# Half-precision value chunks with a scale of their own, evenly spread sums, and half-precision fillers

## The diff under test

Chunks 20 to 23 become split chunks in images 1 to 3. Their taps are scaled by a power of two of their own (found from the value taps in the setup), and the eviction of the value side scales back. ScalarE's sums of the next image follow the evictions as 2, 1, 1, 2, 1, 1, ... in place of 1, 2, 1, 2, ...; chunk 23 is followed by the last sum, where it was chunk 21. The fillers multiply a half-precision view of the identity's first 64 columns, twice as many as before.

```diff
-        SPLIT = (2, 4, 5, 7, 8, 10, 11, 13, 14, 16, 17, 19)
-        SPLIT_RUNS = (slice(2, 18, 3), slice(4, 20, 3))
+        SPLIT = (2, 4, 5, 7, 8, 10, 11, 13, 14, 16, 17, 19, 20, 21, 22, 23)
+        SPLIT_RUNS = (slice(2, 18, 3), slice(4, 20, 3), slice(20, 24))
...
             def keep_warm(bank, count):
-                for _ in range(count):
-                    mm(ps[:, bank, 0:P], ident[:], ident[:], start=True, stop=True)
+                half = ident[:, 0:P // 2].bitcast(f16)
+                for _ in range(2 * count):
+                    mm(ps[:, bank, 0:P], half, half, start=True, stop=True)
...
-                    act.activation(V[:, :, 3 * QK:], V[:, :, 3 * QK:], ACT.Copy, scale=col(QINV, P)).then_inc(s_vscaled, 1)
+                    act.activation(V[:, :, 3 * QK:], V[:, :, 3 * QK:], ACT.Copy, scale=col(VKS, P)).then_inc(s_vscaled, 1)
...
-                                       ps[:, bank:bank + 2, 0:3 * H], ACT.Copy).then_inc(s_qd, 1)
+                                       ps[:, bank:bank + 2, 0:3 * H], ACT.Copy, scale=col(VUN, P)).then_inc(s_qd, 1)
...
                 for n in range(DK):
-                    k2, i = divmod(n, 2)
                     evict(n)
-                    for j in ((0,) if i == 0 else (1, 2)):
-                        c = k2 * 3 + j
-                        if c < AT:
-                            next_sums(c, j, b * (11 if j < 2 else 10) + k2 + 1, c == 0)
+                    for c in range(n + -(-n // 3), n + 1 + n // 3 + 1):
+                        next_sums(c, c % 3, b * (11 if c % 3 < 2 else 10) + c // 3 + 1, c == 0)
...
+            link(setup, v.tensor_reduce(tapsum[:, 0:KC], rawdw[:, 3 * QK:3 * CO, :].rearrange("p (c m) d -> p c (m d)", m=3), AX.X,
+                                        ALU.add, apply_absolute_value=True))
+            link(setup, v.tensor_reduce(col(VTMAX, P), tapsum[:, 0:KC], AX.X, ALU.max))
...
+            link(setup, v.tensor_scalar(col(VTMAX, P), col(VTMAX, P), 1e-20, None, ALU.max))
+            link(setup, v.tensor_scalar(col(VTMAX, P).bitcast(i32), col(VTMAX, P).bitcast(i32), 0x7F800000, None, ALU.bitwise_and))
+            link(setup, v.reciprocal(col(VKS, P), col(VTMAX, P)))
+            link(setup, v.tensor_scalar(col(VKS, P), col(VKS, P), 2.0 ** 7, None, ALU.mult))
+            link(setup, v.tensor_scalar(col(VUN, P), col(VTMAX, P), col(QINV, P), 2.0 ** -7, ALU.mult, ALU.mult))
```

More of the change, by code:

```diff
@@ L267, in build_program @@
         QSC, QINV = 26, 30
+        VTMAX, VKS, VUN = BMAX, WMAX, QSC
         MEANX, VARX, SAX, SBIX, MG2 = 23, 24, 27, 28, 29
@@ L359, in build_program @@
         NLOADS = 13
-        N_BOUND, N_RES, N_QKS, N_AMAX, N_WSC = 6, 9, 23, 28, 31
-        N_QKV = N_WSC + len(OSCS) + 3
+        N_BOUND, N_RES, N_QKS, N_AMAX, N_WSC = 6, 9, 25, 30, 33
+        N_QKV = N_WSC + len(OSCS) + 8
         N_COPIES = 4
```

## The computation

```python
x = x + L0(gn(x))      # group norm, layer norm, 1x1 convolutions to q (96), k and v (24 each),
                       # depthwise 3x3 of q, k, v; channel attention over l2-normed q and k; 1x1 projection
x = x + L1(gn(x))      # 1x1, 3x3, 5x5 and dilated 3x3 convolutions, concatenated, 1x1 convolution

def _dwconv3x3(x, w):  # the part where most of the change acts
    return lax.conv_general_dilated(x, w, (1, 1), 'SAME', feature_group_count=C)
```

## The kernel as it stood

| | |
|---|---|
| median of 3 executions | 1664.78 us (1664.5 to 1666.73) |
| profiled execution, its own time | 1664.77 us |
| span of the profile | 1663.0 us |
| TensorE matmul busy | 1605.5 us, 97% |
| VectorE busy | 1456.9 us, 88% |
| ScalarE busy | 1040.2 us, 63% |
| GpSimd busy | 655.7 us, 39% |
| chain that ended last | TensorE 80%, VectorE 9%, issue 6% |
| depthwise, float32 chunks (L869) | 248.7 us busy, 2160 matmuls |
| depthwise, split chunks (L874) | 120.2 us busy, 1944 matmuls |
| fillers (L813) | 63.2 us busy, 392 matmuls |

### One profiled run, no edit

One profiled execution on the slowest core, in us unless ns is written; L12 is line 12 of the kernel. 1 busy time (PEld: TensorE's weight loads), 2 busy tenths in 40 slices (PEclk: granted clock), 3 DMA queues, 4 the chain that ended last, 5 costly groups with the idle time before them and its releaser, 6 DMA issues.

```text
span 1663.0 us, 38439 instructions
## 1 busy us (share of the span) xinstructions
PE 1605.5 (97%) x13933; PEld 1524.3 (92%) x13933; DVE 1456.9 (88%) x1949; ACT 1040.2 (63%) x1667; POOL 655.7 (39%) x507
## 2 busy tenths in 40 slices
PE   6999989999999999999999999899999999899998
PEld 5999959999999986999999996899999999599998
DVE  6788789999789959999978986999988897799996
ACT  4877676555286868645546776765446677765651
POOL 4888031222289303232248903023226950312232
PEclk9999979999999997999999998899999999799999
DMA  7012205666502202666630220366661131054553
GB/s 197 0 42 73 71 5 138 171 164 180 151 18 59 81 16 48 158 169 178 171 101 15 73 67 1 89 175 176 170 167 48 34 85 36 16 137 127 145 149 100
DMA packets 105042, 166.37 MB, mean 100 GB/s; under 512 B 40266, under 2 KB 78763, under 8 KB 104780
## 3 DMA queue, kind: packets, MB, share of 16 engines
q1 hardware_dynamic: 81772, 138.95, 33.1%
q10 hardware_dynamic: 23168, 26.04, 5.1%
HBM read 52.20 MB, written 25.17 MB: 47 GB/s over the span
## 4 chain that ended last, share of the span: by engine, by line
PE 80%; DVE 9%; issue 6%; ACT 3%; SPq 1%; DMA 1%; DVEq 0%; ACTq 0%
PE ps L1017 41%; PE ps L869 14%; PE ps L844 12%; PE ps L874 7%; PE ps L902 3%; DVE region L1765 1%; PE ps L1012 1%; DVE region L1493 1%; ACT region L1237 1%; DVE region L1340 1%; ACT region L1168 1%; DVE region L1790 1%; ACT region L1193 1%; DVE region L1762 1%; ACT region L1218 0%
## 5 line engine op out<-in xcount | busy, mean ns | idle before, releaser
L1017 PE MATMUL ps<-region,W 128*96 128x256 f16 (+2 forms) x7140 | 790.6, 271 | 16.0 <-DVE region L1790 8.0
L1017 PEld LDWEIGHTS ps<-region,W 128*96 128x96 f16 (+1 forms) x7140 | 779.1, 122 | 19.8 <-DVE region L1790 9.5
L1493 DVE TENSOR_TENSOR region<-V,ps 128x2322 int32<-128x2322 int32 (+2 forms) x104 | 246.9, 2384 | 37.0 <-issue 30.9
L1237 ACT ACTIVATE region<-region 96x1584 f16<-96x1584 f32 (+2 forms) x80 | 98.4, 1272 | 287.5 <-DVE region L1699 287.5
L748 POOL TENSOR_TENSOR region<-region 96x528 f32<-96x528 f32 (+1 forms) x72 | 96.4, 1343 | 437.9 <-DVE region L1765 238.5
L869 PE MATMUL ps<-region 128*128 (+2 forms) x2160 | 248.7, 276 | 8.6 <-DVE region L1493 4.7
L869 PEld LDWEIGHTS ps<-region 128*128 128x128 f32 x2160 | 243.7, 192 | 12.4 <-issue 7.5
L844 PE MATMUL ps<-proj,region 96*128 96x240 f32 x1024 | 208.5, 367 | 0.0
L844 PEld LDWEIGHTS ps<-proj,region 96*128 96x128 f32 x1024 | 194.6, 190 | 12.8
L667 POOL TENSOR_TENSOR region<-region,cbias 128x576 f32 (+1 forms) x124 | 175.7, 1417 | 57.9 <-DVE region L1465 54.2
L738 POOL TENSOR_TENSOR region<-region,X 96x1536 f32<-96x1536 f32 x40 | 116.0, 2901 | 190.1 <-DVE region L1820 190.1
(11 more groups left out here) (249 smaller groups left out, 2139.8 us busy)
## 6 DMA issues: line engine op xcount, KB each, us to landing
region<-region SPq DMA_DIRECT2D x104, 247.5 KB, 4.2
region<-in_x_dram SPq DMA_DIRECT2D x128, 192.0 KB, 2.4
out_dram<-region SPq DMA_DIRECT2D x40, 576.0 KB, 4.3
region<-region ACTq DMA_DIRECT2D x72, 247.5 KB, 2.5
X<-in_x_dram SPq DMA_DIRECT2D x30, 576.0 KB, 6.2
region<-region SPq DMA_DIRECT2D x32, 247.4 KB, 5.1
X<-in_x_dram SPq DMA_DIRECT2D x19, 384.0 KB, 10.4
region<-region SPq DMA_DIRECT2D x24, 185.6 KB, 3.9
```

The costliest lines, as they stand in the source:

```text
L1017: last = mm(o, w, src, start=opens and k == 0, stop=k == len(steps) - 1, skip_group_check=g in (2, 4) or split and ck > 0)
L1237: act.activation(dst[0:C, a:e, x:z], src, ACT.Copy, scale=1.0 if whole else col(SA)).then_inc(s_h, 1)
L1493: v.tensor_tensor(T[:, i, 3 * c:3 * c + m].bitcast(i32).rearrange("p m (i j) -> p m i j", j=3), taps.broadcast_to([P, m, BW // 3, 3]), mas ...
```

## On the chip

Run time went up by 0.88%.

The changed kernel takes 1678.48 us (median of four, 1677.54 to 1683.11) where the kernel before, on the same chip, takes 1664.64 us. The ratio is 1.0088, 95% interval 1.0066 to 1.011: it is slower by 13.8 us. The profiled execution took 1677.83 us, with a span of 1676.1 us against 1663.0.

A forecast was written before the change was run, and what follows sets the result against it. TensorE was taken as nearly always busy in the row convolution, so its own time counts. Terms: -9 - 2 + 15.6 + 1 + 1 = +6.6 us, minus a little for overcounting: 1670 us, range 1663.5 to 1678.

The forecast's parts named there:

- over 1 us more off: At the final sum of +6.6 us: a little taken off for what might be overcounted, giving 1670 us.
- The place of the last sum: End of the depthwise stage: eviction, sum, strip copy and mean lie bare, about 3.9 us in four images, 15.6 us more.
- nothing behind it has slack to take this back: Behind the last chunk: TensorE's Gram products followed at once, so the 15.6 us would stay.
- Value chunks: Row convolution, images 1 to 3: chunks 20 to 23 at half precision save 0.77 us each, 9 us less.
- Evener sums: Small gaps between chunks: even spacing removes part, say 1 us an image in three images, taken as 2 us less.
- Fillers: Before the convolution: half the work shortens nothing, but may leave the clock lower as it begins; 0 to 4 us, 1 likely.
- Setup: In the setup: five small VectorE steps and two reductions more, about 1 us.

## Review

### Why the prediction was wrong

The kernel was forecast at 1670 us, 5.4 slower than before, in a range from 1663.5 to 1678; it took 1678.5, 13.8 us slower. The direction and the main cause were right. What failed is the size: a term of 6.8 us was left out, a gain of 2 us was counted that is not there, and the terms add up to +6.6 us, from which the forecast took over 1 us more off with no row behind it.

- **The place of the last sum is the main cause of the measured outcome.** ScalarE's sum for the next image that TensorE waits for now stands behind the eviction of the last chunk. The forecast put the bare chain of eviction, sum, strip copy and mean at 3.9 us an image, 15.6 us; the trace shows 3.75, 15.0 us. With the sums alone moved in the kernel before, it took 1687.67 us against 1665.85; with the sums alone put back in the changed kernel, it took 1657.23, which is 8.6 us faster than the kernel before.
- **The step that failed: the work behind the wait was left at its old speed.** The forecast said of the 15.6 us that "nothing behind it has slack to take this back". That is true, but it gave the matmuls behind the new wait no term of their own. TensorE comes out of 3.75 us of idle time at a granted clock of 0.54 in image 1 (0.53 to 0.62 in the four images), and the stretch with the first Gram products takes 8.3 to 8.4 us in place of 6.7: 6.8 us over four images, nearly half of what the wait itself costs. With filler matmuls put into the wait, which did not shorten it, the same products took 6.75 us in each image, and the kernel 1673.33 us. This term alone would have moved the forecast to 1676.8. The Trainium skill, "TensorE: Matmul & The Clock Gate", section "HAM oscillation — how this bites in real kernels", describes the same pattern for a kernel that waits for its DMA between short bursts of matmuls: each burst starts at the throttled clock. This case's trace agrees, with 0.54 behind the wait and 1.00 where the wait was filled.
- **Value chunks, forecast -9 us: right, if a little low.** A float32 chunk of 4.07 us became a split one of 3.23 (16.13 us for five), where the forecast had taken 3.30; twelve chunks make 10.1 us. With the old fillers in the changed kernel the three stages were 9.6 us shorter than before, or 10.2 counted to the end of their last matmul; with the new ones 8.8.
- **Evener sums, forecast -2 us: missed.** With the sums alone moved in the kernel before, the depthwise stages of images 1 to 3 took the same time to 0.01 us, counted to the end of their last matmul (90.49, 90.70 and 90.60 us against 90.50, 90.70 and 90.60). The spacing of ScalarE's sums did not set the pace there.
- **Fillers, forecast 0 to 4 us, 1 likely: right in size, wrong in place.** The forecast looked at the start of the second convolution. There the clock did start low (0.50 over 259 to 264 us, where before it was 0.66 at that place), and nothing was lost, as a wait for VectorE a little later went away. The cost lay elsewhere. In image 0 the projection took 54.4 us in place of 52.8 with the old fillers, and the depthwise stage 98.35 in place of 97.32; in image 1 the depthwise stage took 88.05 in place of 87.22. With the old fillers back the changed kernel took 1676.50 us, 2.0 less.
- **Setup, forecast +1 us:** not to be seen. The first projection started 0.3 us later than before in the changed kernel and 0.6 later with the old fillers, but 0.2 earlier with the sums put back, and 0.2 later in the kernel before with the sums moved, which has no new setup.
- **What the forecast had not: 3.5 us came back** in the stretch that ends with the second convolution. The largest part is in image 3, 2.1 us. There the kernel before had waited early in the convolution and come out slow, which this row of its timeline and its windows show:

```profile
1472.47 6.60 PE L1017 MATMUL ps<-region,W 128*96 128x256 f16 x43 [2.46 <-DVE region L1790]
```

```profile
1468.00:1472.00 4.00, 2.01 (x19) 1.00 0.66 144
1472.00:1476.00 4.00, 3.53 (x18) 0.60 0.79 175
1476.00:1480.00 4.00, 4.00 (x37) 0.97 0.14 31
```

  In image 0 the like 43 matmuls took 4.97 us behind a wait of 1.08. In the changed kernel this wait of 2.46 us is absent. It is the fillers that turn this: from the first convolution matmul of image 3 to the end, the three kernels with the new fillers (as changed, with the sums put back, with fillers in the wait) take 207.7 to 207.8 us, and the three with the old ones 209.5 to 210.0. The likely way is that TensorE begins the convolution slowly and so no longer runs ahead of VectorE. That fits the traces (with the old fillers the wait of 2.43 us and a 6.36 us burst are there again), and was not tried by itself. How the 3.5 us would split in other executions stays open.

### What to carry to other kernels

When work is spread more evenly over a loop, look first at where its last piece lands, and at who waits for it: a piece that ended two iterations early was free, and behind the last iteration its whole chain is bare. Price a new TensorE wait as the wait and the slower matmuls behind it; here 3.75 us of idle time cost 1.7 us more. The remedy that pays most is to put the piece back where its chain is hidden (1657.23 us). Fillers in the wait save only the second part (1673.33 us); 3.29 us of them in a wait of 3.9 us were enough, and less was not tried. If nothing waits for fillers, making them shorter wins nothing.

### What the runs showed of the hardware

- The lower clock level showed behind idle stretches of 2.46 us (0.60 in image 3 of the kernel before), 2.72 us (0.58 in image 0 of the changed kernel) and 3.75 us (0.54), and not behind one of 0.62 us (1.00 where fillers stood in the wait). It is not the same each time behind a like idle stretch. In the kernel before, the 43 matmuls of image 1 behind a wait of 2.44 us took 4.97 us, at a granted clock of 1.00, and those of image 3 behind 2.46 us took 6.60. The row of image 1:

```profile
671.64 4.97 PE L1017 MATMUL ps<-region,W 128*96 128x256 f16 x43 [2.44 <-DVE region L1790]
```

  Behind 2.7 us ahead of the depthwise stage, images 0 and 1 of the changed kernel lost 1.0 and 0.8 us against the old fillers, and images 2 and 3 lost nothing (87.18 and 87.26 us against 87.18 and 87.25). With the sums put back it was images 0, 1 and 3 that lost, with fillers in the wait images 0, 1 and 2. So a single profile does not give the price of such a stretch.
- While the cost of a slow burst varies (8.1 to 9.6 us for the 64 Gram products behind the 3.66 us waits, 6.75 us without), the idle wait ahead of it is the same to 0.01 us in the four images.
- Half-precision fillers in twice the number took half the time of the float32 ones: 32 matmuls in 1.95 us against 16 (32 instructions in the trace) in 3.74 us.
